# A decoder layer's recurrence: one copy per spread in place of two, and a new order of the preparation tasks

### What does this kernel compute?

```python
xz = x @ W_in                                   # 256 -> 2 x 512
x_proj, z = jnp.split(xz, 2, axis=-1)
xc = conv1d_causal(x_proj, conv_w)              # 4 taps, per channel
x_conv = jax.nn.silu(xc + conv_b)
dt_in, B_ssm = jnp.split(x_conv @ W_x, 2, axis=-1)     # 16 and 16
dt = jax.nn.softplus(dt_in @ W_dt + b_dt)
A = -jnp.exp(A_log)                             # 512 x 16
# for every time step:
#   h = h * exp(dt[:, :, None] * A) + dt[:, :, None] * B[:, None, :] * x[:, :, None]
#   y = h.sum(axis=2)
y = (y + x_conv * D) * jax.nn.silu(z)
return y @ W_out
```

### Which lines change?

The tiles `dt` and `u` become the halves of one tile `dt_u`, and their copies the halves of `rep`; a spread is one set of four DMA issues in place of two, with twice the bytes. Of block 0, GpSimd issues the last of the four sets (on a semaphore of its own), and ScalarE issues none. The slots of the preparation tasks are new; TensorE's 4 products for x and 4 convolutions now end at slot 23 in place of 18, and the activation of z stands at slot 76 in place of 68.

```diff
@@ -44,13 +44,13 @@
 NB, NDA, NDT, NH = 8, 5, 5, 3
 
 SHIFT = 20
-PE_XNT, PE_X, PE_C = 0, (3, 4, 12, 13), (6, 9, 15, 18)
-PE_PROJ, PE_Z, PE_XS, PE_BR, PE_V = (24, 25, 27, 28), (29, 30, 32, 33), 38, (41, 42, 45, 46), (48, 49, 54, 56)
-ACT_NORM, ACT_XT, ACT_X, ACT_C, ACT_SILU = -2, 6, (9, 10, 20, 21), (15, 18, 24, 27), 31
-ACT_Z, ACT_XS, ACT_BR, ACT_V, ACT_ZS = (35, 36, 38, 39), 45, (48, 49, 52, 53), (55, 57, 61, 63), 68
+PE_XNT, PE_X, PE_C = 1, (5, 6, 15, 17), (8, 12, 19, 23)
+PE_PROJ, PE_Z, PE_XS, PE_BR, PE_V = (27, 28, 30, 31), (33, 34, 36, 37), 42, (45, 46, 49, 50), (52, 53, 58, 60)
+ACT_NORM, ACT_XT, ACT_X, ACT_C, ACT_SILU = -2, 7, (11, 12, 21, 23), (16, 20, 27, 31), 33
+ACT_Z, ACT_XS, ACT_BR, ACT_V, ACT_ZS = (39, 40, 42, 43), 49, (52, 53, 56, 57), (58, 60, 64, 66), 76
 ACT_Z0, ACT_ZS0 = (2, 3, 5, 6), 12
-DVE_MOM, DVE_RES, DVE_DT, DVE_NEXT = -18, (26, 27, 29, 30), (53, 55, 60, 62), 40
-POOL_RSTD, POOL_U = -8, (62, 64, 69, 71)
+DVE_MOM, DVE_RES, DVE_DT, DVE_NEXT = -18, (29, 30, 32, 33), (56, 58, 62, 64), 40
+POOL_RSTD, POOL_U = -8, (65, 67, 71, 73)
 SLOTS = range(-20, 80)
 
 
@@ -138,13 +138,14 @@
         hlast = sb("hlast", [P, TILES])
         zs = sb("zs", [P, 2, KM, CH])
         xc = sb("xc", [P, 2, KM, CH])
-        dt = sb("dt", [P, NDT, CH])
-        u = sb("u", [P, NDT, CH])
-        dt_rep = sb("dt_rep", [P, 2, QC, CH])
-        u_rep = sb("u_rep", [P, 2, QC, CH])
+        dt_u = sb("dt_u", [P, NDT, 2, CH])
+        rep = sb("rep", [P, 2, QC, 2, CH])
         b_rep = sb("b_rep", [P, 2, NG, CH])
         b_in = sb("b_in", [P, NB, CH])
         h = sb("h", [P, NH * QC, CH])
+
+        dt, u = dt_u[:, :, 0, :], dt_u[:, :, 1, :]
+        dt_rep, u_rep = rep[:, :, :, 0, :], rep[:, :, :, 1, :]
 
         psF = ps[:, 0:2 * BANK].rearrange("p (s n) -> p s n", s=2)
         psY = ps[:, 2 * BANK:3 * BANK]
@@ -170,10 +171,18 @@
         saved, skipped, summed, gated = sem("saved"), sem("skipped"), sem("summed"), sem("gated")
         proj_ps, x1_done = sem("proj_ps"), sem("x1_done")
 
-        def spread(eng, src, dst, n, j):
+        rep_pool = sem("rep_pool")
+
+        def rep_sem(n, j):
+            return rep_pool if n == 0 and j == QC - 1 else rep_in[n % 2][j]
+
+        def rep_count(n, j):
+            return (n // 2 + (0 if j == QC - 1 and n % 2 == 0 and n else 1)) * QC * 16
+
+        def spread(eng, n, j):
             for r in range(QC):
-                eng.dma_start(dst[32 * r:32 * r + 32, n % 2, j, :],
-                              src[32 * j:32 * j + 32, n % NDT, :]).then_inc(rep_in[n % 2][j], 16)
+                eng.dma_start(rep[32 * r:32 * r + 32, n % 2, j, :, :],
+                              dt_u[32 * j:32 * j + 32, n % NDT, :, :]).then_inc(rep_sem(n, j), 16)
 
         block = ctx.enter_context(nc.Block())
 
@@ -205,10 +214,8 @@
                 if n >= 2:
                     sp_.wait_ge(exp_ready, 16 * (n - 1))
                     sp_.wait_ge(b_ready, 16 * (n - 1))
-                for j in range(QC):
-                    spread(sp_, u, u_rep, n, j)
-                    if n or j >= 2:
-                        spread(sp_, dt, dt_rep, n, j)
+                for j in range(QC if n else QC - 1):
+                    spread(sp_, n, j)
 
         @block.gpsimd
         def _(pool):
@@ -246,6 +253,8 @@
             pool.wait_ge(pick_ready, 1)
             pool.tensor_copy(pick_b[:, :, :], pick[:, NS:2 * NS].unsqueeze(2).to_broadcast([P, NS, 32])).then_inc(pick_ready, 1)
             inverse_deviation(1)
+            pool.wait_ge(u_ready, 1)
+            spread(pool, 0, QC - 1)
             for t in range(TILES * NQ):
                 q, B, g, j, n = t // TILES, t % TILES // 16, t // QC % NG, t % QC, t // 16
                 if t == TILES * (NQ - 1) + 16:
@@ -255,7 +264,7 @@
                 if B == 0 and j == 0:
                     pool.wait_ge(br_ready, NG * q + g + 1)
                 if g == 0:
-                    pool.wait_ge(rep_in[n % 2][j], (n // 2 + 1) * 2 * QC * 16)
+                    pool.wait_ge(rep_sem(n, j), rep_count(n, j))
                 if j % 2:
                     if t >= NB:
                         pool.wait_ge(scanned, t - NB + 1)
@@ -368,16 +377,12 @@
                 if m % 2:
                     evac_b(0, m - 1)
                     evac_b(0, m)
-                if m == 1:
-                    act.wait_ge(dt_ready, 1)
-                    for j in range(2):
-                        spread(act, dt, dt_rep, 0, j)
             act.wait_ge(consts_ready, 1)
             for t in range(TILES * NQ):
                 q, k = t // TILES, t % TILES
                 B, j, n = k // 16, k % QC, t // 16
                 if k % 16 < QC:
-                    act.wait_ge(rep_in[n % 2][j], (n // 2 + 1) * 2 * QC * 16)
+                    act.wait_ge(rep_sem(n, j), rep_count(n, j))
                 if t >= NDA:
                     act.wait_ge(scanned, t - NDA + 1)
                 act.activation(psA[:, t % NDA, :], dt_rep[:, n % 2, j, :], ACT.Exp,
```

### What did one profiled run look like?

How to read it: one execution, slowest core, us unless ns; L and a number is a source line. 1 busy time by engine, 2 the same in 40 slices (tenths; PEclk the granted TensorE clock), 3 DMA queues, 4 the chain that set the end, 5 groups by cost and what they waited for, 6 DMA issues and landing times. The chain is left out here.

```text
span 823.1 us, 11006 instructions
## 1 busy us (share of the span) xinstructions
PE 637.5 (77%) x3196; PEld 400.5 (49%) x3196; DVE 601.7 (73%) x1009; ACT 421.6 (51%) x744; POOL 453.6 (55%) x324
## 2 busy tenths in 40 slices
PE   4569857996499854653379799999999988899950
PEld 2123212341134210210038699998989964588840
DVE  5767787799977999997987566668777665344316
ACT  2557898587966898553425334434334220244420
POOL 3058698798986989995942212212334236046550
PEclk9789986999689985675589899999999999999985
DMA  7143342334334344464202113313413049655418
GB/s 195 34 109 92 76 99 64 97 87 102 88 79 99 78 105 103 100 186 103 67 0 87 41 61 111 131 46 128 144 54 106 15 133 325 139 152 150 134 27 300
DMA packets 70584, 87.43 MB, mean 106 GB/s; under 512 B 18197, under 2 KB 47320, under 8 KB 70526
## 3 DMA queue, kind: packets, MB, share of 16 engines
q1 hardware_dynamic: 54782, 67.26, 30.7%
q10 hardware_dynamic: 12000, 11.28, 4.3%
q0 software_dynamic: 3744, 8.19, 2.9%
HBM read 36.54 MB, written 18.66 MB: 67 GB/s over the span
## 5 line engine op out<-in xcount | busy, mean ns | idle before, releaser
L262 POOL TENSOR_TENSOR b_in<-u_rep,b_rep 128x1024 f32<-128x1024 f32 x128 | 299.0, 2361 | 72.3 <-DMA dt_rep<-dt 30.1
L477 DVE TENSOR_TENSOR_SCAN h<-ps,hlast,b_in 128x512 f32<-128x512 f32 x256 | 306.3, 1265 | 22.0 <-ACT ps L383 11.1
L383 ACT ACTIVATE ps<-dt_rep,neg_a 128x512 f32<-128x512 f32 x256 | 171.4, 686 | 75.5 <-DVE h L477 60.2
L615 PE MATMUL ps<-h,pick 128*32 128x512 f32 x512 | 84.9, 742 | 70.4 <-DVE h L477 70.0
L512 PE MATMUL ps<-xnT,w_in 128*128 128x512 f32 x128 | 67.8, 677 | 17.6 <-ACT xnT L308 10.3
L615 PEld LDWEIGHTS ps<-h,pick 128*32 128x32 f32 x512 | 11.0, 118 | 134.9 <-DVE h L477 130.5
L917 POOL DMA_INDIRECT rows_by_token<-yt,yrow x46 | 44.9, 975 | 52.4 <-DVE yrow L1254 25.3
L1061 DVE TENSOR_TENSOR p_lo<-ps,p_hi 128x512 fp32r<-128x512 f32 x64 | 35.1, 587 | 42.8 <-ACT p_hi L928 42.6
L1292 PE MATMUL ps<-v_hi,p_hi 128*128 128x256 f32 x208 | 59.7, 287 | 1.2 <-DVE x_res L1158 1.2
L1292 PE MATMUL ps<-v_hi,p_lo 128*128 128x256 f32 x208 | 58.5, 281 | 0.0
L1292 PE MATMUL ps<-v_lo,p_hi 128*128 128x256 f32 x208 | 58.5, 281 | 0.0
(11 more groups left out here) (228 smaller groups left out, 1289.3 us busy)
## 6 DMA issues: line engine op xcount, KB each, us to landing
u_rep<-u SPq DMA_DIRECT2D x256, 64.0 KB, 2.0
dt_rep<-dt SPq DMA_DIRECT2D x248, 64.0 KB, 2.0
mask_sb<-in_mask_BxSxS_ik_dram SPq DMA_DIRECT2D x16, 800.5 KB, 4.5
xt<-rows_by_expert SPq DMA_DIRECT2D x46, 129.0 KB
rows_by_token<-pad ACTq DMA_DIRECT2D x4, 1024.0 KB, 5.1
yb<-rows_by_token SPq DMA_DIRECT2D x4, 512.0 KB, 5.2
yb<-rows_by_token ACTq DMA_DIRECT2D x4, 512.0 KB, 5.9
x_res<-in_x_dram SPq DMA_DIRECT2D x1, 1536.0 KB, 8.7
```

Source lines behind the costliest of these rows:

```text
L262: pool.tensor_tensor(b_in[:, (t - 1) % NB:(t - 1) % NB + 2, :], u_rep[:, n % 2, j - 1:j + 1, :], b_rep[:, q % 2, g, :].unsqueeze(1).to_bro ...
L383: act.activation(psA[:, t % NDA, :], dt_rep[:, n % 2, j, :], ACT.Exp, scale=neg_a[:, k:k + 1]).then_inc(exp_ready, 1)
L477: dve.tensor_tensor_scan(h[:, QC * (s % NH) + j, :], psA[:, t % NDA, :], b_in[:, t % NB, :], hlast[:, k:k + 1], ALU.mult, ALU.add).then_in ...
L615: last = pe.matmul(psY[32 * j:32 * j + 32, :], pick[:, :], h[:, QC * (s % NH) + j, :], start=False, stop=(g == NG - 1))
```

### How fast was the old version?

| | |
|---|---|
| median of 3 runs | 826.59 us |
| profiled execution | 824.91 us, its span 823.1 us |
| VectorE busy in the whole span | 601.7 us (73%) |
| TensorE busy | 637.5 us (77%) |
| first and last exponential of the recurrence | 44.6 and 421.2 us |
| 256 scans | 306.3 us |
| 128 products u * B | 299.0 us |
| 256 exponentials | 171.4 us |
| copies of u (x256) and dt (x248), 64.0 KB each | 2.0 us from issue to landing |

### Faster or slower?

Faster: a run takes 2.7% less time than it did.

The changed kernel takes 803.25 us (median of 4 runs, 801.35 to 805.19), the kernel before, over 4 runs, 826.75 us. The ratio is 0.9734, with a 95% interval of 0.9713 to 0.9755: 22 us less by the ratio, 23.5 us between the two medians. The profiled execution's span went from 823.1 to 802.0 us.

What follows compares the result with a forecast made beforehand. VectorE was taken to set the recurrence's pace, so ending its idle time wins: 5 + 5 + 12 + 3 = 25 us off 826.6 us gives 802 us, 8 times in 10 between 788 and 816.

Steps and rivals of the forecast that it cites:

- what the later tasks return: Tasks packed later in the plan may return some of the 25 us gain; no size was given.
- The start: Start of the recurrence: one copy for two brings all four sets in by about 47 us, ending VectorE's stand; minus 5.
- GpSimd's queue: At the start, GpSimd issues block 0's fourth set, helping bring all four in by about 47 us; within the minus 5.
- The end of the recurrence: Next stage's loads lie ahead of a block's copies, costing 5.82 us; half the issues should remove this; minus 5.
- The gates: VectorE waits 21.0 us in five gates for TensorE's sums; the moved products were to win 12 us of it.
- The move of the last convolution product behind the four-tile sum: At gates behind crowded preparation products, this 3.60 us product moves behind the gate's sum; part of the 12 us.
- a projection product in front of another gate: The first projection no longer waits in front of another gate; part of the 12 us for the gates.
- The activation of z: Gives back part of the 3.52 us stall in front of the scans, but stalls something a little later; minus 3.
- away from the transposed input's copy: Reason given for the activation of z's minus 3: its new place is apart from that copy.
- The forecast's way to the other side: Later tasks crowd second-half gates, z's activation meets exponentials elsewhere; nine gates at 3 us give 829 us; slower: 0.03.

### Why was the prediction right in its size, and where its steps missed?

The kernel took 803.25 us where 802 us was forecast, a gain of 22 us by the ratio (23.5 us between the medians) where 25 was. The main cause is the new set of copies, with half as many DMA issues: alone it is worth 1.4% (11 to 12 us), because SyncE's queue no longer holds up VectorE at the two ends of the recurrence. The new places of the preparation tasks are worth 1.2% together. With the copies alone the kernel took 814.6 us, with the moved tasks alone 816.07 us, with both 803.25 us, against 825 to 827 us before.

Some words first. A gate is VectorE's product of a block's summed states with the activated z; it waits for TensorE's sum of the block's last four tiles. Plan q is the preparation of quarter q, and a slot is the place of a task in it. In plans 2 and 3, slot 4 falls on the tile at which TensorE makes the sum for the gates of tiles 50 and 114, and slot 20 on the tile of the sum for the gates of tiles 66 and 130; a task in an earlier slot stands ahead of that sum.

The last gate came 22.8 us earlier. From VectorE's first scan up to it, the waits that the profiles list shrank by 21.5 us. The gates' waits lost 12.3 us, those for GpSimd's products 10.9, those for ScalarE's exponentials 3.4 and those for the products of the residual 2.3 us. Against that, 3.8 us more went on the step size of the next quarter and 3.6 us on a new wait for the copy of the last states. The forecast had 12, 10 and 3 us for the first three. The step that missed is what the later tasks return: the forecast named it and put it at nothing in its sum, and it came to 7.4 us, of which the unforeseen 2.3 us made up a part. The 12 us of the gates came out partly by luck, since one of the reasons given for it was worth nothing and another one, below, was not named.

- The start, forecast at 5 us: right, 5.0 us. Before, SyncE needed 2.5 us to issue each set of four copies, and there were two sets (dt and u) per 32 channels. Of block 0's eight sets ScalarE issued two and SyncE six, the last at 49.84 us, and VectorE stood 5.07 us. With the copies alone the first gate came at 81.37 in place of 86.41 us. The forecast gave GpSimd's queue a share in this; with the fourth set left to SyncE the kernel took 804.3 us, no measurable difference. What counts is the number of issues. The copies were in a little later than forecast: the exponential for the third set began at 48.00 us, where all four sets were to be in by about 47 us. A set of 64 KB copies took SyncE 2.49 us, one of 128 KB (18.25 us for 28 issues in the profile after) 2.6 us.
- The end of the recurrence, forecast at 5 us: right, 5.9 us. With the copies alone the lead over the kernel before grew from 4.0 us at the gate of tile 210 to 9.9 us at the gate of tile 226. Before, SyncE issued the next stage's loads at 354 to 362 us and then block 14's copies until 382.6 us, one set after the other, and GpSimd stood 7.78 us for the last of them:

```profile
380.14 2.49 SPq L175 DMA_DIRECT2D dt_rep<-dt  x4
```

```profile
384.24 16.20 POOL L262 TENSOR_TENSOR b_in<-u_rep,b_rep 128x1024 f32<-128x1024 f32 x7 [7.78 <-DMA dt_rep<-dt]
```

Before, these copies began at 362.47 us, when VectorE stood at the gate of tile 210 (362.48 us). In the kernel after they begin 6.9 us ahead of that gate (345.64 us):

```profile
338.77 27.77 SPq L184 DMA_DIRECT2D rep<-dt_u  x32
```

- For both points the Trainium skill's page "DMA: Bandwidth & Descriptors", section "Anatomy of one DMA — SWDGE (gpsimd) path", has about 2 us of every DMA as fixed and the rest as bytes over 436 GB/s, for copies that GpSimd issues. By that, 128 KB in place of 64 KB would land 0.15 us later (an estimate). The traces differ: SyncE's copies landed after a median of 2.4 in place of 2.0 us, and GpSimd's own four of 128 KB after 3.9 us. The 0.4 us are still small beside the 2.0, and SyncE's time per issue (0.62 to 0.65 us) is what added up here.
- The gates, forecast to lose 12 of 21.0 us of waits: they lost 12.3 us (22.2 to 9.9 us with the last gate), but the time did not gain all of it, since the new places made new waits. The forecast took the whole wait of a gate as gain. The move of the last convolution product behind the four-tile sum freed three gates (tiles 18, 66 and 130) by 3.4 us each, 10 us in all; put back ahead of the sum, it cost 5 us in time. The gain at the first of them was met 10 us later by a 3.65 us stand: ScalarE does the activation of x for the next quarter, 4.5 us with its two table loads (82.73 to 87.25 us), ahead of the small copy of the last states, which has to be done before the scan may write over those tiles (the kernel's wait on `saved`):

```profile
84.02 1.91 ACT L333 ACTIVATE xc<-xc 128x2048 f32<-128x2048 f32 x1
...
87.88 0.19 ACT L392 ACTIVATE hlast<-h 128x4 f32<-128x4 f32 x1
```

- The forecast also named a projection product in front of another gate. The projections stand behind the sum of slot 20, and the gate that follows them (tile 82 and its like) waited for nothing in either profile, so this was worth nothing. The other two gates that were freed are those of tiles 50 and 114 (1.43 and 4.22 us). For them the first x product, which needs ScalarE's copy of the transposed input, moved from slot 3 to 5 and so behind the sum at slot 4; before, that product waited 4.85 us for the copy and the sum stood behind it. The transposes still stand ahead of the sum (122.18 and 125.02 us in the lines below), and the gate waits for nothing. With z's activation put back at slot 68 and the other tasks in their new slots, these two gates still waited for nothing, and with z's activation alone moved they waited 4.05 and 1.79 us. So it is the other tasks that free them; that it is the first x product among them is read from the timelines and was not tried alone.
- The activation of z, forecast at 3 us: with it back at slot 68 the changed kernel took 807.87 us, 3.6 us more by the ratio and 6.4 us later at the last gate; with it alone moved the kernel before took 821.08 us, 4.6 us less by the ratio and 2.5 us earlier at the last gate. So it is worth about 4 us, known to a microsecond or two. The reason given, that it is now away from the transposed input's copy, holds for z of quarter 2 but not for z of quarter 1, for which slot 76 falls at tile 49 and the copy of the next plan at tile 51. ScalarE's timeline after shows it ahead of the copy (L317):

```profile
122.24 1.28 ACT L303 ACT_TABLE_LOAD   x1
123.53 1.91 ACT L303 ACTIVATE zs<-zs 128x2048 f32<-128x2048 f32 x1
125.46 1.28 ACT L304 ACT_TABLE_LOAD   x1
126.76 1.30 ACT L388 ACTIVATE ps<-rep,neg_a 128x512 f32<-128x512 f32 x2
128.00 1.00 ACT L317 ACTIVATE xnT<-ps 128x1024 f32<-128x1024 f32 x1
```

- This fits the gate of tile 66, which kept 4.81 of its 5.01 us, while its twin a quarter later, at tile 130, fell from 5.00 to 1.98 us. TensorE can begin the x products only at 129.05 us, 0.3 us behind the gate of tile 50, and is then busy without a gap up to the gate's sum at 152.80 us. A quarter later it begins them at 218.00 us, 1.5 us ahead of the gate of tile 114, and needs the same 23.7 us up to the sum. Moving the activation for quarter 1 away from the copy was not tried, so that this is the cause is read from the timelines and not shown.

```profile
122.18 1.97 PE L512 MATMUL ps<-ident,xn 128*128 128x128 f32 x8
125.02 1.93 PE L620 MATMUL ps<-h,pick 128*32 128x512 f32 x8 [0.87 <-DVE h L482]
129.05 5.64 PE L517 MATMUL ps<-xnT,w_in 128*128 128x512 f32 x8 [2.10 <-ACT xnT L317]
...
149.27 3.60 PE L532 MATMUL ps<-xp,conv_d 128*128 128x512 f32 x8
152.80 1.07 PE L620 MATMUL ps<-h,pick 128*32 128x512 f32 x8
```

- TensorE's clock has a part in this wait as well. The eight matmuls of the first two x products took 5.64 us, where eight of the same kind took 3.70 us at 69.64 us. From 115 to 132 us TensorE's granted clock was 0.50, its 1.2 GHz level, after TensorE had been busy for 0.2 us of the five from 115 to 120; from 69 to 78 us it was 1.00. In the kernel before it was 0.50 from 120 to 133 us as well, so this is not what the change won. The 1.9 us more lie in the unbroken run of work ahead of the sum for the gate of tile 66.
- The table loads cost 1.28 us each in every profile, and 4.5 us pass from the first load to the next exponential. The Trainium skill's page "ScalarE: Activation LUTs", section "What ACT_TABLE_LOAD costs", states 1283 ns for the load, with which the trace agrees, and 1380 ns of drain beside it, which the trace does not show: the activation begins 0.01 us after the load's end.
- The forecast's way to the other side, that the later tasks would crowd the gates of a plan's second half, did not come: no gate at tiles 82 and 98 or from 146 to 242 waits in the profile after. Where later slots cost something is the step size of the next quarter, for which VectorE waited 5.7 in place of 1.9 us.

### What carries over to other kernels?

Where a queue sends many equal copies in turn, count the issues: a set of four with twice the bytes took the queue 2.6 in place of 2.5 us, so tiles that are consumed together should lie together and travel together. A small task in an engine's list costs what it does by standing ahead of or behind the sum that another engine waits for; one product of 3.6 us moved by four slots was worth 5 us. Do not book the whole wait of a point as gain: look at what stands ready to hold the engine within the next few steps, here a table switch on ScalarE that took one of three gains back.

### What was not expected of the hardware?

A VectorE operation that reads two operands from SBUF took four times as long while GpSimd ran a product. In the kernel before, one such step took 2.83 us where its twin took 0.69 us, and it ended 0.55 us after GpSimd's product of 43.73 to 46.25 us:

```profile
42.63 0.69 DVE L426 SCALAR_TENSOR_TENSOR dt<-dt,u 128x512 f32<-128x512 f32 x1 [1.30 <-ACT u L367]
...
43.97 2.83 DVE L426 SCALAR_TENSOR_TENSOR dt<-dt,u 128x512 f32<-128x512 f32 x1
```

```profile
43.73 2.52 POOL L262 TENSOR_TENSOR b_in<-u_rep,b_rep 128x1024 f32<-128x1024 f32 x1 [13.93 <-DMA u_rep<-u]
```

The Trainium skill's page "SBUF — State Buffer", section "Who interferes with whom", has the two engines share one pair of ports, which the one that comes first keeps for its whole instruction; the trace agrees with it here, with the product begun 0.24 us earlier. In the kernel whose fourth set of block 0's copies was left to SyncE, four normalizing steps took 3.40 in place of 1.38 us beside GpSimd's first product. The scans, which read one operand from PSUM, ran at 1.2 us each beside the same products.

GpSimd's set of copies is not free either. With it, in the kernel after, the second of SyncE's sets was waited for until 45.87 us by ScalarE, and GpSimd's first product began at 46.01 us; with all four sets issued by SyncE, GpSimd began at 44.05 us. So the fourth set came earlier and the second later, and the two kernels took the same time within the measurement. Why the second set is later was not tested.
